# One stage in place of two: half of the output tiles placed inside the turns of the last scan block

## The chip, the cores and the metric

The kernel runs on one core of a Trainium2 chip. TensorE (PE, with PEld for its weight loads), VectorE (DVE), ScalarE (ACT) and GpSimd (POOL) each work through an instruction list of their own, in order; SyncE (SP) issues the transfers. They wait for one another on semaphores, which the kernel sets and waits for by hand. The metric is the device time in microseconds, lower is better.

## The reference

Two layers over 2 x 1024 tokens of width 512; between the branches stand layer norms `(x - m) / sqrt(v + eps)`.

```python
# layer 0: rotary causal attention of 32 heads, then a dense layer whose rows and columns are
# masked by a softmax over 64 centroids
# layer 1, first half: selective scan of 1024 channels, 16 states each, over the tokens
dA  = jnp.exp(dt_t[..., None] * A)
dBx = dt_t[..., None] * B_t[:, None, :] * x_t[..., None]
h   = dA * h + dBx
y   = jnp.einsum('bdn,bn->bd', h, C_t)      # plus D * x, gated by silu(z), then out_proj_w
# layer 1, second half: a base product, and the two best of 8 experts as low-rank products
# (rank 16), weighted by the softmax of the two best gate values, times 2.0
```

After the scan, each token takes the product with `out_proj_w`, a layer norm and the sum with its residual; a second layer norm, the gate and base products and the sum with the bias; a third layer norm and the last sum.

## The kernel before, in words

Four stages run one after the other: `attention_stage`, `dense_stage`, `scan_stage`, `out_stage`. Each is a block with a barrier at its end, and `clear` zeroes the stage's semaphores on SP, one instruction each, before the next begins.

`scan_stage` goes over four blocks of 512 tokens (`k` = 0 to 3) and in each over eight channel tiles of 128 (`m` = 0 to 7). One pair (k, m) is a **turn**, and a turn has sixteen **steps**, one for each state n. In a step ACT writes `exp(dt*A)` to a bank of the PSUM (L1326), DVE runs the recurrence over the 512 tokens (L1483, tile `hs`), POOL multiplies the state by the token's C (L1383, tile `hc`), and PE adds that to the turn's sum with an identity product (L1161, `add_state`). The drive `dbx` of twelve states comes from DVE, two at a time (L1457), that of the other four from POOL (L1371). At step 2 DVE closes the sum of the turn before it (L1440, `gate`, tile `yo`), which SP stores to DRAM. POOL makes the next turn's `u_sb` at step 11 (`take_u`, L1362), from the step sizes that DVE finishes at step 10 (`steps`, L1432); ACT copies it to the PSUM at step 15 (`copy_u`, L1277). The rings tie the engines together: a scan waits for the `hc` four states back, an `hc` for the `add_state` eight back. In blocks 0 to 2 the turns also project the next block's inputs and run its convolution (`tap`, L1424); block 3 has no next block, so its turns lack that work.

`out_stage` then loads the scan's output again and works on sixteen tiles of 128 tokens. One pass of its loop does, on PE, tile i's product with `out_proj_w` (L1653, eight matmuls, each recorded as two), the turning of tile i-1 (L1662), of the low-rank part of tile i-2 (L1669), its base product (L1673, L1675), and the gate product of tile i-1 (L1684). DVE takes the statistics of three layer norms a tile (L658, L660), applies them (L1796, L1803, L1811), adds the bias (`result`, L1745) and picks and mixes the two experts in some ten small operations (`pick` L1735 to L1740, `mixture` L1750 to L1767). ACT has only the two small operations of a layer norm's root (L651, L653) and the copies out of the PSUM (L1704, L1710); POOL has the two sums (L1723, L1728).

## Time and profile before

| what | value |
|---|---|
| median of 3 runs | 2285.04 us (2284.85 to 2286.21) |
| the profiled execution, its own time | 2285.66 us |
| its span, first to last instruction | 2283.9 us |
| mean granted TensorE clock | 0.940 of 2.4 GHz |
| busy over the span: PE, DVE, ACT, POOL | 85%, 74%, 51%, 43% |

An engine's busy share over the span is a mean over four stages with different limits, so what counts for a change in the last two stages is read from these alone. Times in the rows are microseconds from the span's start.

### The profile page before, as it was taken

To read this page: it belongs to the slowest core of one execution; us is meant where nothing else is said; L and a number is where in the kernel's file an instruction comes from. 1 tells how busy PE (TensorE), PEld (TensorE's weight loads), DVE (VectorE), ACT (ScalarE), POOL (GpSimd) and SP (SyncE) were. 2 spreads that over 40 slices of the span, in tenths; PEclk is the share of its full clock that TensorE was granted. 3 is DMA by queue.
4 is the path that set the end of the run, shared out by engine and by line. 5 is a ranking of instruction groups with operands and counts; after the bars stand their busy time and mean duration, and the time that the engine had idled before them with its cause. 6 is when DMAs were issued, how large, how long until landed. Compare 5 with 4: busy or idle time off the path is not lost. (4 is left out here: it accounts for less than half of the span.)

```text
span 2283.9 us, 29490 instructions
## 1 busy us (share of the span) xinstructions
PE 1931.1 (85%) x7500; PEld 815.3 (36%) x7500; DVE 1692.8 (74%) x2531; ACT 1169.0 (51%) x2435; POOL 986.3 (43%) x775
## 2 busy tenths in 40 slices
PE   5699999899999569857888888888898777758997
PEld 3244444344443135423333233333333222214543
DVE  5578678477677037574899989998999899963554
ACT  3166566565665423146677666666766654431111
POOL 1000000000000011120799989998999889961211
PEclk9799999999999779979999999999999898989999
DMA  4353253352350352022400040004000300013210
GB/s 153 70 89 77 51 89 72 58 89 52 58 94 7 72 148 67 5 73 75 181 29 28 19 181 21 26 28 176 28 28 23 152 16 9 9 48 146 86 67 28
DMA packets 89158, 155.66 MB, mean 68 GB/s; under 512 B 14703, under 2 KB 52335, under 8 KB 84288
## 3 DMA queue, kind: packets, MB, share of 16 engines
q1 hardware_dynamic: 89023, 154.08, 25.1%
q8 instruction: 59, 0.97, 0.2%
q14 instruction: 76, 0.61, 0.1%
HBM read 119.47 MB, written 34.08 MB: 67 GB/s over the span
## 5 line engine op out<-in xcount | busy, mean ns | idle before, releaser
L1383 POOL TENSOR_TENSOR hc<-hs,work 128x512 f32<-128x512 f32 x512 | 671.0, 1331 | 87.0 <-DVE hs L1483 78.8
L1161 PE MATMUL ps<-hc,identity 128*128 128x512 f32 x1024 | 549.0, 644 | 112.7 <-POOL hc L1383 103.0
L1326 ACT ACTIVATE ps<-dts,na 128x512 f32<-128x512 f32 x512 | 346.9, 684 | 208.1 <-DVE hs L1483 206.2
L520 ACT ACTIVATE probs<-ps 128x512 f32<-128x512 f32 (+1 forms) x608 | 316.0, 577 | 242.6 <-PE ps L430 148.4
L1161 PEld LDWEIGHTS ps<-hc,identity 128*128 128x128 f32 x1024 | 184.2, 198 | 459.9 <-POOL hc L1383 318.1
L1483 DVE TENSOR_TENSOR_SCAN hs<-ps,state,dbx 128x512 f32<-128x512 f32 x256 | 317.8, 1275 | 15.2 <-ACT ps L1326 11.4
L1483 DVE TENSOR_TENSOR_SCAN hs<-ps,dbx 128x512 f32<-128x512 f32 x256 | 305.0, 1212 | 13.4 <-ACT state L1282 5.6
L636 POOL TENSOR_TENSOR t_sin<-q_swap,cos_sin 128x512 f32<-128x512 f32 x32 | 41.6, 1300 | 615.1 <-DVE q_swap L557 615.1
L594 DVE TENSOR_REDUCE mx<-ps 128x1 f32<-128x512 f32 (+3 forms) x432 | 271.3, 666 | 34.5 <-PE ps L394 19.0
L394 PE MATMUL ps<-k,q 96*128 96x512 bf16 (+3 forms) x768 | 228.7, 340 | 18.6 <-DMA q<-split_parts 10.4
L1457 DVE TENSOR_TENSOR dbx<-ps,work 128x1024 f32<-128x1024 f32 x192 | 231.5, 1206 | 12.0 <-ACT ps L1277 12.0
L594 DVE TENSOR_REDUCE nm<-ps 128x1 f32<-128x384 f32 (+3 forms) x176 | 105.9, 640 | 162.1 <-PE ps L397 160.8
L427 PE MATMUL ps<-q,k 99*128 99x512 bf16 (+3 forms) x768 | 211.1, 329 | 15.9 <-DMA q<-m_parts 6.2
L361 PE MATMUL ps<-xnT,w 128*128 128x512 f32 (+1 forms) x384 | 202.7, 621 | 12.1 <-DMA w<-in_w_qkv 5.3
L441 PE MATMUL ps<-probs,va 128*32 128x512 f32 (+3 forms) x1536 | 160.0, 499 | 5.2 <-ACT probs L520 4.7
L1371 POOL TENSOR_TENSOR dbx<-u_sb,work 128x512 f32<-128x512 f32 x128 | 162.4, 1269 | 0.0
L394 PEld LDWEIGHTS ps<-k,q 96*128 96x128 bf16 x768 | 75.8, 100 | 173.6 <-DVE mx L594 90.5
L819 POOL TENSOR_TENSOR work<-x_sb,up 128x512 f32<-128x512 f32 x16 | 20.2, 1263 | 263.8 <-DVE up L853 263.8
L1653 PE MATMUL ps<-t_wo,t_y 128*128 128x512 f32 x256 | 114.3, 601 | 21.5 <-DMA t_y<-y_d 21.5
L1139 PE MATMUL ps<-scan_in,wzr 128*128 128x512 f32 x256 | 131.1, 607 | 0.0
L1125 PE MATMUL ps<-scan_in,wxr 128*128 128x512 f32 x256 | 116.9, 600 | 2.7 <-ACT scan_in L1343 2.7
L427 PEld LDWEIGHTS ps<-q,k 99*128 99x128 bf16 x768 | 73.0, 98 | 115.9 <-ACT probs L520 58.5
(178 smaller groups left out, 2410.8 us busy)
## 6 DMA issues: line engine op xcount, KB each, us to landing
work<-bc_d SPq DMA_DIRECT2D x32, 1024.0 KB, 10.3
split_parts<-parts SPq DMA_DIRECT2D x32, 384.0 KB, 5.4
k<-split_parts SPq DMA_DIRECT2D x96, 128.0 KB, 4.6
q<-split_parts SPq DMA_DIRECT2D x96, 128.0 KB, 4.4
wxr<-in_w_in SPq DMA_DIRECT2D x32, 256.0 KB, 2.7
wzr<-in_w_in SPq DMA_DIRECT2D x32, 256.0 KB, 2.6
y_d<-yo SPq DMA_DIRECT2D x32, 256.0 KB, 2.1
t_y<-y_d SPq DMA_DIRECT2D x4, 2048.0 KB, 10.0
```

The lines of the kernel that those rows point to most:

```text
L361: mm = pe.matmul(pr_ps, w3[:, par, w, k, :], xnT[:, k, tokens(base, tb)], start=(k == 0), stop=(k == KC - 1))
L394: mm = pe.matmul(bank[:, y * w:y * w + w], q6[0:QK, head, i * P:i * P + P], k6[0:QK, head, BLK * p:BLK * p + w], start=True, stop=not diag)
L427: mm = pe.matmul(slot[:, y * w:y * w + w], k6[:, head, j * P:j * P + P], q6[:, head, hi - w:hi], start=True, stop=not diag)
L441: mm = pe.matmul(o_ps[VW * h:VW * h + VW, lo:hi], va[:, j, VW * h:VW * h + VW], probs[:, j % 2, h, lo:hi], start=(j == 0), stop=(n in COPY ...
L520: act.activation(probs[:, j % 2, h:h + heads, hi - w:hi], st_ps[u % SLOTS][:, 0:heads * w].rearrange("p (x n) -> p x n", x=heads), ACT.Exp ...
L594: dve.tensor_reduce(out, bank[:, 0:heads * w].rearrange("p (x n) -> p x n", x=heads), AX.X, ALU.max, negate=True).then_inc(a.max_rd, 1)
L1161: pe.matmul(ps[:, PY, :], keep.ident[:], hc[:, n % HC_RING, :], start=False, stop=(n == NS - 1)).then_inc(s.ys, 1)
L1326: act.activation(ps[:, PDA + DA_SLOT[n], :], dts[:, par, :], ACT.Exp, scale=col(na, m, n)).then_inc(s.da, 1)
L1371: pool.tensor_tensor(dbx[:, n % RING, :], u_sb[:], bcb[:, n, :], ALU.mult).then_inc(s.dbp, 1)
L1383: pool.tensor_tensor(hc[:, n % HC_RING, :], hs[:, n % RING, :], bcb[:, NS + n, :], ALU.mult).then_inc(s.hc, 1)
L1457: dve.tensor_tensor(dbx[:, n % RING:n % RING + 2, :], u.unsqueeze(1).broadcast_to([P, 2, BLK]), bcb[:, n:n + 2, :], ALU.mult).then_inc(s.d ...
L1483: dve.tensor_tensor_scan(hs[:, n % RING, :], ps[:, PDA + DA_SLOT[n], :], dbx[:, n % RING, :], 0.0 if zero_start else col(state, m, n), ALU ...
```

## The change

`out_stage` is gone, and its work stands in `scan_stage`. Tiles 0 to 7 (blocks 0 and 1, whose scan output has long been stored) ride along with turns 0 to 7 of block 3: each engine's `out_beside(m, n)` puts pieces of tiles m, m-1 and m-2 at chosen steps of turn m. Tiles 8 to 15 follow the last turn in a loop like the old one, in the same block. The eight turns of block 3 are written out where a hardware loop held six of them. To find room, the work uses tiles that block 3 has done with (`work`, `scan_in`, `wxr`, `wzr`, `acc`, `pad`, `xw`, `xw_one`), and the output weights are loaded near the end of block 2. The scan's output is loaded again a token tile at a time, in pieces of 512 bytes, instead of four tiles at once. The applying of the three layer norms moves from DVE (one operation each) to ACT (three more operations each, `norm`). All semaphores are cleared once, at the end.

```diff
+NT = B * ST
+WITH_SCAN = MT
+LAST = NB - 1
+ALL_STATES = NB * MT * NS
...
+            if k == LAST:
+                for m in range(MT):
+                    turn(k, m, m % 2)
+                return
...
+                    if last and k == LAST - 1:
+                        out_weights()
...
+                    if k == LAST:
+                        if m == 0:
+                            sp.wait_ge(s.pz, NB * MT)
+                            sp.dma_start(bb, base_b.rearrange("(a n) -> a n", a=1).broadcast_to([P, D])).then_inc(o.bb, 16)
+                            sp.wait_ge(s.xw_sel, NB * MT)
+                            sp.dma_start(wu, w_up).then_inc(o.w2, 16)
+                            load_x(0)
+                        if m + 1 < WITH_SCAN:
+                            load_y(m + 1)
+                        if m >= 2:
+                            store_out(m - 2)
+                        if m + 1 < WITH_SCAN:
+                            load_x(m + 1)
...
+                def out_weights():
+                    sp.wait_ge(s.pz, LAST * MT)
+                    for c in range(KC):
+                        sp.dma_start(xnT[:, c, 0:LAST * BLK].rearrange("p (i n) -> p i n", n=D),
+                                     w_tail[c * LAST * P:(c + 1) * LAST * P, :].rearrange("(i p) n -> p i n", p=P)).then_inc(o.w, 16)
+                    sp.dma_start(wgl[:], w_gate_low.rearrange("(c p) n -> p c n", p=P)).then_inc(o.w2, 16)
...
+                    sp.dma_start(y_buf(t), y_out[t // TB, :, :, t % TB * P:t % TB * P + P]).then_inc(done, 16)
...
-                sp.wait_ge(i1.store, 16 * NB)
+                sp.wait_ge(s.dbx, NB * MT * (NS - NPD))
+                sp.wait_ge(s.dbp, NB * MT * NPD)
+                for t in range(WITH_SCAN, LAST * TB):
+                    load_y(t)
+                sp.wait_ge(s.hc, ALL_STATES)
+                for t in range(WITH_SCAN, NT):
+                    load_x(t)
                 store(NB, 0, 0)
-                for q in y_store:
-                    sp.wait_ge(q, 16 * NB * MT // 2)
+                for t in range(LAST * TB, NT):
+                    load_y(t)
+                for t in range(WITH_SCAN - 2, NT):
+                    store_out(t)
...
+                def base(t, c):
+                    if c == 0:
+                        if t < WITH_SCAN - 1:
+                            pe.wait_ge(o.lev, t + 1)
+                        elif t != WITH_SCAN:
+                            pe.wait_ge(o.bs, t if t < WITH_SCAN else t - 1)
+                    if c < KC:
+                        pe.matmul(ps[:, base_bank(t), :], xT_buf(t)[:, c * P:c * P + P], w_rows(MT + c), start=(c == 0), stop=False)
+                    else:
+                        pe.wait_ge(o.lev, t + 1)
+                        pe.matmul(ps[:, base_bank(t), :], lowT, wu, start=False, stop=True).then_inc(o.base, 1)
...
+                def out_beside(m, n):
+                    if n < MT:
+                        out_proj(m, n)
+                    t = m - 1
+                    if t >= 0:
+                        if n == 2:
+                            turn_out(t)
+                        if n == 5:
+                            gate_low(t)
+                        if n == 11:
+                            turn_low(t)
+                        for c in {13: (0,), 14: (1, 2), 15: (3, 4)}.get(n, ()):
+                            base(t, c)
...
+                for i in range(WITH_SCAN, NT + 2):
+                    if i < NT:
+                        for m in range(MT):
+                            out_proj(i, m)
+                    if i <= NT:
+                        turn_out(i - 1)
+                    if i - 2 >= WITH_SCAN - 1:
+                        turn_low(i - 2)
+                        for c in range(KC + 1):
+                            base(i - 2, c)
+                    if i <= NT:
+                        gate_low(i - 1)
...
+                def norm(cols, t, src, dst, sems, used, before):
+                    mv, ln, rs = cols
+                    ag_done, ln_done, rs_done, nm_done, cen_done, done = sems
+                    act.wait_ge(ag_done, t + 1)
+                    act.activation(ln, mv[:, 1:2], ACT.Ln, bias=LN_EPS).then_inc(ln_done, 1)
+                    act.wait_ge(ln_done, t + 1)
+                    act.activation(rs, ln, ACT.Exp, scale=-0.5).then_inc(rs_done, 1)
+                    act.wait_ge(rs_done, t + 1)
+                    act.activation(ln, mv[:, 0:1], ACT.Copy, scale=-1.0).then_inc(nm_done, 1)
+                    act.wait_ge(nm_done, t + 1)
+                    if used is not None and before >= 0:
+                        act.wait_ge(used, before + 1)
+                    act.activation(dst, src, ACT.Identity, bias=ln).then_inc(cen_done, 1)
+                    act.wait_ge(cen_done, t + 1)
+                    act.activation(dst, dst, ACT.Copy, scale=rs).then_inc(done, 1)
...
+                def out_beside(m, n):
+                    if n == 3 and m >= 1:
+                        norm_second(m - 1)
+                    if n == 7 and m >= 2:
+                        norm_third(m - 2)
+                    if n == 8 and m >= 1:
+                        out_turned(m - 1)
+                    if n == 12 and m >= 1:
+                        second_weight(m - 1)
+                    if n == NS - 1:
+                        norm_first(m)
+                        if m >= 1:
+                            low_turned(m - 1)
...
+                for i in range(WITH_SCAN, NT + 3):
+                    if WITH_SCAN - 1 <= i - 2 < NT:
+                        second_weight(i - 2)
+                    if WITH_SCAN - 2 <= i - 3:
+                        norm_third(i - 3)
+                    if i < NT:
+                        norm_first(i)
+                    if i <= NT:
+                        out_turned(i - 1)
+                    if WITH_SCAN - 1 <= i - 2 < NT:
+                        low_turned(i - 2)
+                    if i < NT:
+                        norm_second(i)
...
+                            if k == LAST and n == 7 and m >= 2:
+                                finish(m - 2)
+                            if k == LAST and n == 13:
+                                add_out(m)
...
+                def out_stats(which, t, src, st_done, ag_done):
+                    st, mv = st_cols(which, t)
+                    dve.bn_stats(st, src).then_inc(st_done, 1)
+                    dve.wait_ge(st_done, t + 1)
+                    dve.bn_aggr(mv, st).then_inc(ag_done, 1)
...
+                    dve.tensor_tensor(res_buf(t), ps[:, base_bank(t), :], bb, ALU.add).then_inc(o.bs, 1)
+                    dve.wait_ge(o.bs, t + 1)
+                    out_stats(3, t, res_buf(t), o.st3, o.ag3)
...
+                    dve.wait_ge(o.top, 3 * t + 3)
+                    dve.tensor_copy(idf[:, j, :], idx[:, j, 0:2]).then_inc(o.idx, 1)
+                    dve.wait_ge(o.wt, t + 1)
+                    dve.tensor_scalar(total[:, j:j + 1], second[:, j:j + 1], 1.0, None, ALU.add).then_inc(o.sum, 1)
+                    dve.wait_ge(o.sum, 5 * t + 1)
+                    dve.reciprocal(wt[:, j, 0:1], total[:, j:j + 1]).then_inc(o.sum, 1)
+                    dve.wait_ge(o.sum, 5 * t + 2)
+                    dve.tensor_tensor(wt[:, j, 1:2], second[:, j:j + 1], wt[:, j, 0:1], ALU.mult).then_inc(o.sum, 1)
+                    dve.wait_ge(o.idx, t + 1)
+                    dve.wait_ge(o.sum, 5 * t + 3)
+                    for i in range(2):
+                        dve.tensor_scalar(mix[:, j, i, :], eid[:], idf[:, j, i:i + 1], wt[:, j, i:i + 1],
+                                          ALU.is_equal, ALU.mult).then_inc(o.sum, 1)
+                    dve.wait_ge(o.sum, 5 * t + 5)
+                    dve.tensor_tensor(mix[:, j, 0, :], mix[:, j, 0, :], mix[:, j, 1, :], ALU.add).then_inc(o.mix, 1)
+                    dve.wait_ge(o.mix, t + 1)
+                    if t >= 1:
+                        dve.wait_ge(o.ltr, t)
+                    dve.scalar_tensor_tensor(low.rearrange("p (e r) -> p e r", r=RE),
+                                             low_banks(t)[0][:, NE:NE + NL].rearrange("p (e r) -> p e r", r=RE), SCALING,
+                                             mix[:, j, 0, :].unsqueeze(2).broadcast_to([P, NE, RE]),
...
+                def out_beside(m, n):
+                    if n == 0 and m >= 1:
+                        stats_second(m - 1)
+                    if n == 3 and m >= 2:
+                        result(m - 2)
+                    if n == 8 and m >= 1:
+                        pick(m - 1)
+                    if n == 11:
+                        if m >= 1:
+                            mixture(m - 1)
+                        stats_first(m)
...
-def out_stage(nc, ctx, ps, keep, x2_in, y_in, w_out, w_gate_low, w_base, base_b, w_up, expert_ids, out):
...
-        run(out_stage, nc, ps, namedtuple("keep", "ident")(ident), x2, y, t["w_out"], t["w_gate_low"], t["w_base"], t["L1_ffn_base_b"], t["w_up"],
-                  t["expert_ids"], out)
+            run(scan_stage, nc, ps, keep, work, xnT, small, t["w_in"], bc, x2, y, t["w_tail"], t["w_gate_low"],
+                t["L1_ffn_base_b"], t["w_up"], t["expert_ids"], out)
```

Where the instructions stand now is shown at three places, each in a full turn of block 3. On DVE, this is the last turn of before, whole but for its ends (`yo` is the gate at step 2, `hs` a scan, `dbx` a pair of drives):

```order
L1440 TENSOR_TENSOR yo<-ps,sz 128x512
L1483 SCALAR_TENSOR_TENSOR hs<-ps,state,dbx 128x512 x2
L1457 TENSOR_TENSOR dbx<-ps,work 128x1024
L1483 SCALAR_TENSOR_TENSOR hs<-ps,state,dbx 128x512 x2
L1457 TENSOR_TENSOR dbx<-ps,work 128x1024
L1483 SCALAR_TENSOR_TENSOR hs<-ps,state,dbx 128x512 x2
L1457 TENSOR_TENSOR dbx<-ps,work 128x1024
L1483 SCALAR_TENSOR_TENSOR hs<-ps,state,dbx 128x512 x4
L1457 TENSOR_TENSOR dbx<-ps,work 128x1024
L1483 SCALAR_TENSOR_TENSOR hs<-ps,state,dbx 128x512 x3
```

After, step 9 to step 11 of turn 3 (`dts` are the step sizes; the rows from `t_idf` to `xw_one<-ps,t_mix` are `mixture` of tile 2, the last row begins the first statistics of tile 3):

```order
L1882 TENSOR_TENSOR dbx<-ps,work 128x1024
L1908 SCALAR_TENSOR_TENSOR hs<-ps,state,dbx 128x512 x2
L1777 SCALAR_TENSOR_TENSOR dts<-ps,keep_rows 128x512
L1908 SCALAR_TENSOR_TENSOR hs<-ps,state,dbx 128x512
L1832 CAST t_idf<-t_idx 128x2
L1834 TENSOR_SCALAR total<-second 128x1
L1836 RECIPROCAL t_wt<-total 128x1
L1838 TENSOR_TENSOR t_wt<-second,t_wt 128x1
L1842 TENSOR_SCALAR t_mix<-eid,t_idf,t_wt 128x8 x2
L1845 TENSOR_TENSOR t_mix<-t_mix 128x8
L1849 SCALAR_TENSOR_TENSOR xw_one<-ps,t_mix 128x128
L1790 BN_STATS n_st<-ps 128x6
```

Eight small operations and a pair of statistics stand now between scan 11 and scan 12, where scan followed scan; `pick` of tile 2 stands likewise after scan 8, `result` of tile 1 with its statistics after scan 3, and the second statistics of tile 2 after scan 0.

On POOL, after, steps 2 to 13 of turn 3 (`scan_in` and `pad` hold the output tiles' sums):

```order
L1719 TENSOR_TENSOR hc<-hs,work 128x512 x6
L1689 TENSOR_TENSOR scan_in<-scan_in,pad 128x512
L1719 TENSOR_TENSOR hc<-hs,work 128x512
L1707 TENSOR_TENSOR dbx<-u_sb,work 128x512
L1719 TENSOR_TENSOR hc<-hs,work 128x512
L1707 TENSOR_TENSOR dbx<-u_sb,work 128x512
L1719 TENSOR_TENSOR hc<-hs,work 128x512 x2
L1698 TENSOR_TENSOR u_sb<-dts,xc 128x512
L1719 TENSOR_TENSOR hc<-hs,work 128x512 x2
L1683 TENSOR_TENSOR scan_in<-scan_in,acc 128x512
```

Two sums are new in each turn, after `hc` 7 (`finish`) and after `hc` 13 (`add_out`); the order of the rest stays.

On PE, after, the end of turn 4 and the beginning of turn 5 (`pad` is the turned tile of before, `wzr` holds a token tile of the scan's output, `xw_one` the low-rank part):

```order
L1349 MATMUL ps<-identity,xw_one 128x128
L1385 MATMUL ps<-hc,identity 128x512 x2
L1359 MATMUL ps<-scan_in,pad 128x512
L1385 MATMUL ps<-hc,identity 128x512
L1359 MATMUL ps<-scan_in,pad 128x512 x2
L1385 MATMUL ps<-hc,identity 128x512
L1359 MATMUL ps<-scan_in,pad 128x512
L1362 MATMUL ps<-xw,xw_one 128x512
L1385 MATMUL ps<-hc,identity 128x512
L1315 MATMUL ps<-scan_in,wzr 128x512 x3
L1325 MATMUL ps<-identity,acc 128x128 x4
L1418 MATMUL ps<-xc,skip 128x512
```

The base product of tile 3 stands between the `add_state` of steps 12 to 15 of its turn, and three products and the turning of tile 4 stand ahead of the next turn's `skip` product (L1418), where before L1161 was followed by L1192 alone.

## Rows read from the trace of the kernel before

**Rows 1.** The stages in windows: busy time by engine, granted clock, DMA.

```profile
1240.00:1820.00 580.00, 500.27 (x1032) 185.48 (x1030) 549.11 (x529) 381.94 (x771) 520.18 (x402) 0.96 0.17 64
1850.00:2037.00 187.00, 136.29 (x244) 45.93 (x244) 182.56 (x163) 89.22 (x144) 174.74 (x143) 0.91 0.03 10
2062.00:2258.00 196.00, 194.35 (x590) 97.43 (x590) 100.93 (x330) 30.71 (x133) 36.20 (x29) 0.99 0.21 78
```

**Rows 2.** The chain that ended last: start, us, what.

```profile
2062.13 15.90 PE ps L1653 x32
...
2093.81 6.87 PE ps L1653 x16
2100.67 0.44 PE ps L1662 x4
2101.22 3.44 PE ps L1673 x8
2104.66 0.86 PE ps L1675 x2
2105.51 0.93 PE ps L1684 x8
2106.44 6.87 PE ps L1653 x16
...
2245.41 6.88 PE ps L1653 x16
```

**Rows 3.** The timeline where the scan ends and the output stage begins.

```profile
2033.92 3.64 DVE L1483 TENSOR_TENSOR_SCAN hs<-ps,state,dbx 128x512 f32<-128x512 f32 x3
2041.47 0.34 SPq L1064 DMA_DIRECT2D y_d<-yo  x1
2047.91 0.40 SPq L1621 DMA_DIRECT2D t_wo<-in_w_out  x1
```

**Rows 4.** DVE's timeline, block 3, from one gate to the next.

```profile
1989.52 0.67 DVE L1440 TENSOR_TENSOR yo<-ps,sz 128x512 f32<-128x512 f32 x1
...
2003.48 2.46 DVE L1483 TENSOR_TENSOR_SCAN hs<-ps,state,dbx 128x512 f32<-128x512 f32 x2
...
2009.90 1.28 DVE L1483 TENSOR_TENSOR_SCAN hs<-ps,state,dbx 128x512 f32<-128x512 f32 x1 [0.48 <-ACT ps L1326]
...
2017.07 0.67 DVE L1440 TENSOR_TENSOR yo<-ps,sz 128x512 f32<-128x512 f32 x1
```

**Rows 5.** POOL's timeline in the same turn.

```profile
2004.56 2.49 POOL L1383 TENSOR_TENSOR hc<-hs,work 128x512 f32<-128x512 f32 x2
2007.01 1.26 POOL L1362 TENSOR_TENSOR u_sb<-dts,xc 128x512 f32<-128x512 f32 x1
2008.24 4.95 POOL L1383 TENSOR_TENSOR hc<-hs,work 128x512 f32<-128x512 f32 x4
```

**Rows 6.** DVE's timeline, the last two tiles of the output stage.

```profile
2268.15 0.17 DVE L1735 COPY logit<-ps 128x8 f32<-128x8 f32 x1 [5.05 <-PE ps L1684]
...
2268.78 0.67 DVE L1745 TENSOR_TENSOR t_res<-ps,bb 128x512 f32<-128x512 f32 x1
2269.37 0.16 DVE L1750 CAST t_idf<-t_idx 128x2 f32<-128x2 uint32 x1
...
2271.01 0.68 DVE L658 BATCH_NORM_STATS2 t_st<-t_res 128x6 f32<-128x512 f32 x1
...
2277.30 0.69 DVE L1745 TENSOR_TENSOR t_res<-ps,bb 128x512 f32<-128x512 f32 x1 [4.28 <-PE ps L1675]
2278.03 0.69 DVE L658 BATCH_NORM_STATS2 t_st<-t_res 128x6 f32<-128x512 f32 x1
2278.76 0.18 DVE L660 BATCH_NORM_AGGREGATE t_mv<-t_st 128x2 f32<-128x6 f32 x1
```

**Rows 7.** One DVE line of the dense stage, with its spread: min/median/max ns.

```profile
L862 DVE TENSOR_SCALAR hit<-ex,d_inv x16: 254/1290/1357, 851.9 to 960.1; 128x64 f32<-128x64 f32 x16
```

**Rows 8.** The timelines of POOL and DVE around one of them.

```profile
902.33 1.27 POOL L819 TENSOR_TENSOR work<-x_sb,up 128x512 f32<-128x512 f32 x1 [7.18 <-DVE up L853]
902.36 1.29 DVE L862 TENSOR_SCALAR hit<-ex,d_inv 128x64 f32<-128x64 f32 x1
```

**Rows 9.** Groups of ACT in block 3.

```profile
L1270 ACT ACTIVATE keep_rows<-keep_rows 128x512 f32<-128x512 f32 x6 | 3.8, 630 | 0.2
L1277 ACT ACTIVATE ps<-u_sb 128x512 f32<-128x512 f32 x6 | 3.6, 602 | 15.0 <-POOL u_sb L1362 15.0
```

**Rows 10.** Timelines of ACT and PE behind the last output product.

```profile
2253.49 0.20 ACT L653 ACTIVATE t_rs<-t_ln 128x1 f32<-128x1 f32 x1
2253.60 0.58 ACT L1704 ACTIVATE t_xnT<-ps 128x512 f32<-128x512 f32 x1
2254.08 0.27 ACT L1710 ACTIVATE t_lowT<-ps 128x128 f32<-128x128 f32 x1
2256.09 1.02 PE L1675 MATMUL ps<-wu,t_lowT 128*128 128x512 f32 x2
```

**Rows 11.** The page's list of transfers: KB each, us from issue to landing.

```profile
y_d<-yo SPq DMA_DIRECT2D x32, 256.0 KB, 2.1
t_y<-y_d SPq DMA_DIRECT2D x4, 2048.0 KB, 10.0
```

**Rows 12.** Groups of DVE and POOL in block 3, 1843 to 2037 us.

```profile
L1383 POOL TENSOR_TENSOR hc<-hs,work 128x512 f32<-128x512 f32 x114 | 142.3, 1271 | 13.4 <-DVE hs L1483 11.4 <-PE ps L1161 1.2
L1483 DVE TENSOR_TENSOR_SCAN hs<-ps,state,dbx 128x512 f32<-128x512 f32 x114 | 140.7, 1274 | 4.7 <-ACT ps L1326 2.7 <-DVE dbx L1457 1.5 <-issue 0.4
```

More of the change, by code:

```diff
@@ L948, in scan_weights, with scan_stage @@
                (w.dp[:], t["d_skip"]))
[L951 removed]
+def scan_stage(nc, ctx, ps, keep, work, xnT, weights_in, w_in, bc, x2_out, y_out, w_tail, w_gate_low, base_b, w_up, expert_ids, out):
     r = semaphores(nc, ctx, "r", "a neg dt_ones")
@@ L963, in scan_stage @@
     bc_load = [ctx.enter_context(nc.semaphore(f"m_bc{i}")) for i in range(NBC)]
+    o = semaphores(nc, ctx, "t", "w w2 bb y0 y1 x0 x1 x2 o st1 ag1 ln1 rs1 nm1 cen1 up x3 st2 ag2 ln2 rs2 nm2 cen2 xn tr ev gl top "
+                   "idx pick wt sum mix scl ltr lev base bs st3 ag3 ln3 rs3 nm3 cen3 up3 fin out0 out1 out2 out3")
+    y_tail = [ctx.enter_context(nc.semaphore(f"t_y{t}")) for t in range(WITH_SCAN, NT)]
+    x_tail = [ctx.enter_context(nc.semaphore(f"t_x{t}")) for t in range(WITH_SCAN, NT)]
+    out_store = (o.out0, o.out1, o.out2, o.out3)
     wx, wz, y_store = (s.wx0, s.wx1), (s.wz0, s.wz1), (s.y0, s.y1)
@@ L999, in scan_stage @@
         up, xn = hs[:, 0:2, :], dbx[:, 0:2, :]
+        wgl = sb("wgl", [P, KC, NE + NL])
+        eid = sb("eid", [P, NE])
+        logit, top8 = sb("logit", [P, 2, NE]), sb("t_top", [P, 2, 8])
+        idx, idf = sb("t_idx", [P, 2, 8], mybir.dt.uint32), sb("t_idf", [P, 2, 2])
+        gap, total, second = sb("gap", [P, 2]), sb("total", [P, 2]), sb("second", [P, 2])
+        wt, mix = sb("t_wt", [P, 2, 2]), sb("t_mix", [P, 2, 2, NE])
+        wu = xw[:].rearrange("p m n -> p (m n)")
+        low, lowT = xw_one[:, 0, :], xw_one[:, 1, :]
@@ L1052, in turn @@
                         load(k, m + 1, 1 - par)
+                    if last and k == LAST - 1:
+                        load_y(0)
                     if scans and from_on(k * MT + m, 1):
@@ L1149, in step_sizes @@
                         px_read(q + MT)
+                    if not isinstance(q, int) or q <= LAST * MT:
+                        pass
+                    elif q > LAST * MT + 1:
+                        pe.wait_ge(o.ev, q - LAST * MT - 1)
                     if first:
@@ L1404, in _ @@
                     turns(pool, k, turn)
+                for i in range(WITH_SCAN, NT + 3):
+                    if i - 3 >= WITH_SCAN - 2:
+                        finish(i - 3)
+                    if i < NT:
+                        add_out(i)
             @block.vector
@@ L1534, in _ @@
                     turns(dve, k, turn)
+                stats_second(WITH_SCAN - 1)
                 gate(NB * MT - 1, MT - 1, 1)
-        clear(nc, (*r, *i1, *s, *bc_load))
+                dve.wait_ge(s.hc, ALL_STATES)
+                for i in range(WITH_SCAN, NT + 3):
+                    if WITH_SCAN - 1 <= i - 2 < NT:
+                        pick(i - 2)
+                    if WITH_SCAN - 2 <= i - 3:
+                        result(i - 3)
+                    if WITH_SCAN - 1 <= i - 2 < NT:
+                        mixture(i - 2)
+                    if i < NT:
+                        stats_first(i)
+                        stats_second(i)
+        clear(nc, (*r, *i1, *s, *bc_load, *o, *y_tail, *x_tail))
 def keeps(k):
```

409 lines of the change are left out of this document (171 added, 238 removed).

## The prediction

> **What bounds the kernel now.** I read the stages in windows first. In blocks 0 to 2 of the scan and in block 3 DVE works 95% and 98% of the time and POOL 90% and 93%, PE 86% and 73%; in the output stage PE works 99% of its window and POOL 18% [rows 1]. So the two stages have different limits, and the change lays PE's stage over one where DVE and POOL are full.
>
> The chain of waits says the same of the output stage: from the first product at 2062.13 to the last one's end at 2252.29 it is PE alone, a tile every 12.63 us (6.87 + 0.44 + 0.11 + 3.44 + 0.86 + 0.93; start to start 2106.44 - 2093.81) [rows 2]. The first tiles run slower: two tiles' products take 15.90 us there, 13.74 later. Between the last scan's end at 2037.56 and the first product PE stands 24.6 us: gate, store, barrier, clears, weights and the loading of y [rows 3]. In block 3 a turn takes 27.55 us from gate to gate, and DVE's only wait of size in it is 0.48, ahead of scan 15 [rows 4]; over seven turns the scans waited 4.7 us in all [rows 12]. POOL is late by turns: when scan 11 is through at 2004.66, it has just begun one `hc` and owes another and `u_sb` [rows 4, 5].
>
> **What goes.** (1) The gap of 24.6 us shrinks to the way from the last scan to the gate. POOL's `hc` 13, `add_out`, `hc` 14 and 15 take 1.23 each (4.95 for four [rows 5]) from scan 13's end, that is 2.6 after the last scan; PE's two base products and last `add_state` behind them 2.4, the gate 0.67: about 5.6. That is -19.0. The first y tile is sent for when the last drives are done, some 9 us ahead of its product. A tile is 512 KB, and 2048 KB landed in 10.0 [rows 11], so 2.5 to, at four times that for the small pieces, 10 us: at most about 1 late.
>
> (2) Eight tiles in place of sixteen. The first pass has no base product, but a hole while tile 8's norm goes through ACT ahead of tile 7's gate product: about 11.4. Then six passes of 12.63 and 6.87 to the end of the last product: 94.1 for 190.2, so -96.1. Does ACT keep up, now that it applies the norms? From the product's end to the copied low-rank part: statistics 0.69 and 0.18, three small operations of 0.20, two wide ones of 0.60 and 0.63, copies of 0.58 and 0.27 [rows 6, 9, 10], some 0.2 of gaps: 3.75. PE wants it after 0.44 + 0.11 + 3.44 = 3.99 [rows 2]. It fits by 0.2 us, and PE stays the bound. The hole costs granted clock as the first tiles show (15.90 for 13.74, at most 2.2): +1.5.
>
> (3) The end, 31.6 us from the last product. `result` now takes its statistics (0.9) ahead of `mixture`, twice on the way out: +1.8. The last norm takes four ACT operations more and one DVE operation less: +0.9. The clears: from the store at 2041.47 to 2047.91 are 6.4 us, 2.1 of them the landing [rows 3, 11], so 4.3 for 68 clears with their barrier; 134 come at the end now: +8.5. Together +11.2.
>
> **What block 3 has to take in.** Durations are the output stage's [rows 6]: `result` with statistics 2277.30 to 2278.94, 1.64; two more statistics 1.8; `pick` 0.63; `mixture` 1.64. That is 5.7 us of DVE a turn. Turn 0 has 0.9, turn 1 lacks `result`: 4.1, six turns have 5.7: 39.2. The wait of 0.48 ahead of scan 15 goes six times, because `u_sb` is ready before the longer step 11 ends: 36.3. DVE is full, so nothing hides this.
>
> (4) The dispute is over small operations beside a busy POOL. One line of the dense stage is a small DVE operation that sometimes meets a POOL sum: 0.254 us at its shortest, 1.290 in the middle [rows 7]. The one at 902.36 began 0.03 after a sum and ended 0.05 after it [rows 8]: it waited for the whole of it. In the output stage `pick` and `mixture` never met that; in block 3 POOL has 25.8 us of work a turn (21 operations of 1.23) plus two sums, 28.3. Seven of the moved operations are like L862, from SBUF to SBUF, or take two SBUF operands: `gap`, `t_idf`, `total`, `t_wt`, twice `t_mix` and their sum. Bounds: nothing, since an operation on 1 to 8 elements may be spared; or all seven wait 1.04, 7.3 us a turn, 51 in seven turns. I go step by step. `gap` after scan 8 meets the end of `finish` or `hc` 7, 0.6 to 0.9. At scan 11 POOL owes three operations, 3.7 us [rows 5]; as each of the `mixture` operations waits for the one ahead of it, one POOL operation slips in at a time, until POOL has nothing left, for it needs scan 12. So `mixture` ends some 0.9 after POOL runs dry, 4.7 in place of 1.64: +3.1. Together 3.9, seven times: +27.5.
>
> The Trainium skill, "SBUF — State Buffer", section "Who interferes with whom", has a rule for this: a DVE instruction in a two-port mode, or with two SBUF inputs, and a GpSimd instruction that reads SBUF block each other for the whole of the first. The rows 7 and 8 agree with it; by the rule taken alone the sum keeps its 27.5, and without it loses them.
>
> The other engines have room. PE's turn: 18 products of 0.86 (half of 16 recorded in 6.87) now, and 13 more, with 0.44, 0.11 and 0.93: 28.1 of 36.6 us. ACT does three norms of 2.1 and 1.1 of copies on top of 48% [rows 1]. Two waits are new in line: PE's base product, with `add_state` 13 to 15 queued behind it, waits for `norm_first` and the low-rank copy, 2.4 after the statistics of step 11; eight products later, at 9.3, the sum is ready, and DVE comes to the gate only at 12.5 (seven scans, three pairs, one pair of statistics). And the factor of scan 15 stands behind `norm_first` and `copy_u`: 3.7, when DVE gets there at 4.7. SP's queue: the weights' 3.4 MB go out early in block 2's last turn, where DMA is busy 17% [rows 1], ahead of the state's broadcast by a turn and a half; y, x and the stores of a tile go out at the gate and are wanted a turn later.
>
> **Sum.** -19.0 - 96.1 + 1.5 + 11.2 + 36.3 + 27.5 = -38.6. The profiled span is 2283.9, so 2245.3; the median lies 1.1 above that span: 2246.
>
> **The rivals.** A: the small operations are spared POOL's lock. For it: they are 1 to 8 elements wide, and no row shows such a one beside POOL. Against: 64 elements waited in full. 27.5 less: 2219. B: heavier waits, all seven in full, or ACT's 0.2 us in the tail is not there (a pass of 13.6 adds 7), or POOL's delay reaches the gate: 2256 to 2275. C, slower: PE falls to the lower clock in block 3. At 1.2 GHz a turn's 28.1 us become 56.2, 19.6 over my 36.6, seven times: +137, 2383. It decides when a turn passes 42 us (102 us of gain over seven turns, on 27.55), that is when the granted clock over block 3 is under 0.67. For it: the clock is 0.91 there, lower than elsewhere, since PE pauses. Against: the blocks with 86% PE have 0.96, and the change fills the pauses [rows 1]. D: the tiles do not ride along, a turn growing by a tile's whole 12.6 because one engine's queue waits on another's in a ring: +89 instead of 64, 2271. The margins above speak against it.
>
> **How the numbers follow.** Forecast with the waits, 2232 to 2256: 0.58. A: 0.2. B and D: 0.16. C: 0.04. Less than 0.2% either way, which is about what a measurement here cannot tell from nothing: 0.01, and 0.01 for slower by something else. Faster 0.94. The range goes from A with a slightly cheaper end, 2214, to seven full waits a turn, 2270.
>
> **What would show it.** In the profile after: turns 2 to 6 of 36 to 37 us from gate to gate, the eight tail products 12.6 apart; `t_mix`, `t_wt` and `t_idf` at 0.8 to 1.3 us beside POOL in block 3 and at 0.16 to 0.29 in the tail (A: short in both); DVE still 95% busy in block 3; about 5.6 us from the last scan to the next product; a granted clock of 0.9 or more there. I am wrong if turns take 33 (A), or over 40 with PE or ACT named as what scans wait for.

## The result and the profile after

The changed kernel takes 2248.61 us (median of 4 runs, 2248.47 to 2250.22), the kernel before 2284.94 beside it: a ratio of 0.9839, 95% interval 0.9825 to 0.9854, so 36 us less. The forecast was 2246.0. The profiled execution took 2248.62 us, its span is 2246.8, its mean granted clock 0.943.

The same stages in windows, kernel after: block 3 from its first scan to its last one's end, the gap up to the first product of the tail, the products of the tail, and the end behind the last of them (columns as in [rows 1]).

```profile
1814.24:2098.13 283.89, 243.86 (x567) 104.66 (x566) 270.95 (x329) 156.59 (x302) 222.10 (x179) 0.91 0.16 54
2098.13:2105.35 7.22, 6.44 (x14) 2.46 (x13) 1.57 (x4) 2.05 (x5) 2.67 (x3) 0.95 1.13 314
2105.35:2202.40 97.05, 93.68 (x280) 46.58 (x281) 36.66 (x140) 47.89 (x125) 17.71 (x14) 0.98 0.17 56
2202.40:2246.80 44.40, 21.41 (x57) 10.06 (x55) 10.29 (x39) 11.99 (x32) 5.05 (x4) 0.76 0.06 22
```

The middle two rows are what the change gains: 7.2 us where 24.6 stood [rows 3], 97.05 where the products of sixteen tiles took 190.2 [rows 2]. The first and the last are what it pays. Block 3 took 222.0 us before (first scan at 1815.55, last one's end at 2037.56), the end 31.6. In block 3 DVE is busy 95% of the time (270.95 of 283.89) and PE 86%: DVE is still what a turn is made of.

The chain that ended last, kernel after, its tail:

```profile
2105.35 7.15 PE ps L1315 x16
2116.29 2.18 PE ps L1341 x8
2118.47 7.37 PE ps L1315 x16
...
2129.83 0.98 PE ps L1362 x2
...
2144.49 6.87 PE ps L1315 x16
...
2157.25 6.87 PE ps L1315 x16
```

It reads like [rows 2] (L1315 is what L1653 was there, L1362 what L1675 was), with two differences. From product to product it is 12.76 us (2157.25 - 2144.49), not 12.63, and the low-rank product takes 0.98 where it took 0.86: it waits 0.12 for ACT, whose wide operations are these in the tail:

```profile
L1547 ACT ACTIVATE work<-work,n_rs 128x512 f32<-128x512 f32 x18 | 13.0, 722 | 0.6
L1545 ACT ACTIVATE work<-ps,n_ln 128x512 f32<-128x512 f32 x6 | 4.1, 688 | 0.2
```

And the first pass, with a hole ahead of its gate product, takes 13.1 us from product to product (2105.35 to 2118.47).

Groups of DVE in block 3, kernel after:

```profile
L1842 DVE TENSOR_SCALAR t_mix<-eid,t_idf,t_wt 128x8 f32<-128x8 f32 x14 | 9.2, 701 | 0.8
L1823 DVE TENSOR_TENSOR gap<-t_top 128x1 f32<-128x1 f32 x7 | 7.0, 1006 | 0.2
L1838 DVE TENSOR_TENSOR t_wt<-second,t_wt 128x1 f32<-128x1 f32 x7 | 6.5, 928 | 0.2
L1832 DVE CAST t_idf<-t_idx 128x2 f32<-128x2 uint32 x7 | 6.1, 867 | 0.0
L1785 DVE TENSOR_TENSOR yo<-ps,sz 128x512 f32<-128x512 f32 x8 | 5.4, 676 | 2.6 <-PE ps L1385 2.6
L1845 DVE TENSOR_TENSOR t_mix<-t_mix 128x8 f32<-128x8 f32 x7 | 1.2, 167 | 0.2
L1834 DVE TENSOR_SCALAR total<-second 128x1 f32<-128x1 f32 x7 | 1.0, 140 | 0.0
```

The same lines in the tail, where POOL is idle four fifths of the time:

```profile
L1842 DVE TENSOR_SCALAR t_mix<-eid,t_idf,t_wt 128x8 f32<-128x8 f32 x18 | 4.4, 288 | 1.0
L1838 DVE TENSOR_TENSOR t_wt<-second,t_wt 128x1 f32<-128x1 f32 x9 | 1.4, 159 | 0.3
L1823 DVE TENSOR_TENSOR gap<-t_top 128x1 f32<-128x1 f32 x9 | 1.4, 158 | 0.3
L1832 DVE CAST t_idf<-t_idx 128x2 f32<-128x2 uint32 x9 | 1.2, 135 | 0.0
```

Four of the forecast's seven operations grow in block 3: over seven turns `gap` by 5.9 us (7 x 0.848), `t_idf` by 5.1, `t_wt` by 5.4, `t_mix` by 5.8 (14 x 0.413; it is the first of each two that grows, to 1.12 us, the second takes its 0.28). That is 22.2 us in all. `total`, the second `t_mix` and the sum of the halves (L1845) don't grow. And the gate (`yo`) has a new wait, 2.6 us for PE in four of the turns; before, it waited for nothing in block 3.

What such a wait is made of shows in the timeline of one mixture, kernel after, DVE first, then POOL:

```profile
1943.17 0.96 DVE L1832 CAST t_idf<-t_idx 128x2 f32<-128x2 uint32 x1
1944.05 0.14 DVE L1834 TENSOR_SCALAR total<-second 128x1 f32<-128x1 f32 x1
1944.42 0.93 DVE L1838 TENSOR_TENSOR t_wt<-second,t_wt 128x1 f32<-128x1 f32 x1
1945.45 1.32 DVE L1842 TENSOR_SCALAR t_mix<-eid,t_idf,t_wt 128x8 f32<-128x8 f32 x2
1946.81 0.17 DVE L1845 TENSOR_TENSOR t_mix<-t_mix 128x8 f32<-128x8 f32 x1
...
1942.84 2.49 POOL L1719 TENSOR_TENSOR hc<-hs,work 128x512 f32<-128x512 f32 x2
1945.28 1.27 POOL L1698 TENSOR_TENSOR u_sb<-dts,xc 128x512 f32<-128x512 f32 x1
```

POOL has three operations to do, and three DVE operations each end where one of them ends: `t_idf` at 1944.1, in the middle of the two `hc`; `t_wt` at 1945.3, at the end of the second; the first `t_mix` at 1946.5, with `u_sb`. Then POOL has nothing left, and the last operations run at their own speed. The whole takes 4.04 us (to the start of the statistics at 1947.21), where the forecast had 4.7. It is 4.04 in six of the seven turns. In the last it is 3.40, because `t_idf` comes there 0.3 us before the end of a POOL operation and takes 0.32.

### The profile page after: what moved, and what is told of

It reads as the page before. It is cut to its first block and busy times, and to the rows that moved or that the text cites. A ratio compares the mean times of both kernels' runs of the same rounds, so it can differ in the third digit from the quotient of the medians.

```text
span 2246.8 us, 28903 instructions
## 1 busy us (share of the span) xinstructions
PE 1921.2 (86%) x7500; PEld 817.6 (36%) x7500; DVE 1685.8 (75%) x2483; ACT 1242.4 (55%) x2578; POOL 988.4 (44%) x775
## 5 line engine op out<-in xcount | busy, mean ns | idle before, releaser
L397 PE MATMUL ps<-mask_b,ident_b 128*128 128x128 bf16 x512 | 103.6, 228 | 0.0
```

## The experiments

The kernels ran in three groups, each beside the kernel before. A difference to the changed kernel is given as that of the two ratios to before, times 2285 us; beside it stands what the trace has from block 3's first scan to the last instruction, 432.6 us in the changed kernel, since what lies ahead of block 3 moves by 2 to 5 us from one execution to the next.

**The small operations spared.** In the riding tiles no small operation keeps two SBUF inputs or goes from SBUF to SBUF with more than one column.

```diff
-dve.tensor_tensor(gap[:, j:j + 1], top8[:, j, 1:2], top8[:, j, 0:1], ALU.subtract)
+dve.tensor_scalar(gap[:, j:j + 1], top8[:, j, 1:2], top8[:, j, 0:1], None, ALU.subtract)
...
-dve.tensor_copy(idf[:, j, :], idx[:, j, 0:2])
+for i in range(2):
+    dve.tensor_copy(idf[:, j, i:i + 1], idx[:, j, i:i + 1])
...
-dve.tensor_tensor(wt[:, j, 1:2], second[:, j:j + 1], wt[:, j, 0:1], ALU.mult)
+dve.tensor_scalar(wt[:, j, 1:2], second[:, j:j + 1], wt[:, j, 0:1], None, ALU.mult)
...
-    dve.tensor_scalar(mix[:, j, i, :], eid[:], ...)
+    dve.tensor_scalar(halves(t, i), eid[:], ...)          # ps bank 7 for t < 7
+dve.tensor_copy(mix[:, j, 1, :], halves(t, 1))
-dve.tensor_tensor(mix[:, j, 0, :], mix[:, j, 0, :], mix[:, j, 1, :], ALU.add)
+dve.tensor_tensor(mix[:, j, 0, :], halves(t, 0), mix[:, j, 1, :], ALU.add)
```

> In the tiles that ride with block 3, no small operation of pick and mixture has two SBUF inputs or goes from SBUF to SBUF with more than one element: gap and t_wt take their second number as a per-partition scalar, the cast of the indices is two operations on one column, both halves of the mixture are written to PSUM, one is copied back and the sum reads one operand from PSUM. Two operations more a tile, the same chain of waits. Theory (the small operations wait for a whole POOL operation): the 0.7 to 1.1 us that gap, t_idf, t_wt and t_mix take in block 3 fall to 0.13 to 0.3, about 3.3 us a turn, so some 20 to 24 us less than after, 2225 to 2229, turns of 32.5 to 33. Rival (it is the number of small operations in a chain, each with its wait, that costs): nothing falls, two operations more cost 0.3 a turn, 2249 to 2251.

Measured: 2223.59 us, ratio 0.9734 (0.9718 to 0.9750), 24.0 us less than the changed kernel; in the trace 23.2 less. DVE's groups in block 3, this kernel:

```profile
L1846 DVE TENSOR_SCALAR ps<-eid,t_idf,t_wt 128x8 f32<-128x8 f32 x14 | 3.3, 284 | 0.8
L1823 DVE TENSOR_SCALAR gap<-t_top 128x1 f32<-128x1 f32 x7 | 1.5, 214 | 0.2
L1842 DVE TENSOR_SCALAR t_wt<-second,t_wt 128x1 f32<-128x1 f32 x7 | 1.5, 213 | 0.2
L1836 DVE CAST t_idf<-t_idx 128x1 f32<-128x1 uint32 x14 | 1.3, 138 | 0.0
```

The same results by operations of another form, two more of them, and the waits are gone: 0.14 to 0.28 us each beside a POOL that does the same work. It is not the number of operations, nor their chain of waits. The gates of the middle turns stand 32.8 us apart, as expected. The window of block 3 says what else went:

```profile
1811.51:2072.94 261.43, 232.19 (x568) 98.82 (x567) 250.39 (x343) 156.62 (x302) 221.46 (x179) 0.98 0.18 58
```

22.5 us less than the 283.89 above; DVE's busy time fell by 20.6, and the gate's 2.6 us of waits for PE are none here. The granted clock of the block rose from 0.91 to 0.98.

**Three small operations more, in two forms.** Behind `pick`, in turns 1 to 7; nothing uses what they write.

```diff
+for i in range(3):
+    dve.tensor_tensor(junk[...], top8[:, j, 1:2], top8[:, j, 0:1], ALU.subtract)         # first kernel
+    dve.tensor_scalar(junk[...], top8[:, j, 1:2], top8[:, j, 0:1], None, ALU.subtract)   # second kernel
+    dve.wait_ge(o.dum, 3 * t + i + 1)
```

> Three small operations more behind pick in turns 1 to 7, 128x1 with two SBUF inputs, each waiting for the one before it; their result is used by nothing. Theory (each waits for the POOL operation that is running): at step 8 POOL has an hc and finish or take_u queued, so up to three operations slip in, 0.3 to 1.2 us each, 1.5 to 3.5 a turn: 10 to 24 us more than after, 2259 to 2273. Rival (small operations cost their own 0.15 to 0.2 us): 3 to 4 us more, 2252 to 2253.

> The same three operations more behind pick in turns 1 to 7, 128x1, but with one SBUF input and the second number as a per-partition scalar; their result is used by nothing. Theory (only two SBUF inputs, or a copy in a fast mode, wait for POOL): 0.13 to 0.17 us each, 0.5 a turn, 3 to 4 us more than after, 2252 to 2253. Rival (every small DVE operation beside a busy POOL waits): as with two inputs, 10 to 24 us more.

Measured: with two SBUF inputs 2266.55 us, ratio 0.9920 (0.9905 to 0.9935), 18.5 more than the changed kernel (trace 17.1); with one 2256.04, ratio 0.9875 (0.9858 to 0.9892), 8.2 more (trace 7.4). Their groups, the first kernel's and then the second's:

```profile
L1828 DVE TENSOR_TENSOR junk<-t_top 128x1 f32<-128x1 f32 x21 | 16.5, 787 | 0.5
```

```profile
L1828 DVE TENSOR_SCALAR junk<-t_top 128x1 f32<-128x1 f32 x21 | 4.3, 206 | 0.5
L1786 DVE TENSOR_TENSOR yo<-ps,sz 128x512 f32<-128x512 f32 x8 | 5.5, 686 | 4.0 <-PE ps L1386 4.0
```

The same subtraction of the same two numbers costs 0.787 us in one form and 0.206 in the other: the theory holds for the operation. The 0.787 is a mean of two kinds. Three of them in the timeline, first kernel, DVE and then POOL:

```profile
1940.52 2.58 DVE L1828 TENSOR_TENSOR junk<-t_top 128x1 f32<-128x1 f32 x3
...
1940.38 1.27 POOL L1720 TENSOR_TENSOR hc<-hs,work 128x512 f32<-128x512 f32 x1
1941.61 1.27 POOL L1708 TENSOR_TENSOR dbx<-u_sb,work 128x512 f32<-128x512 f32 x1
```

The first ends with `hc` (1.16 us), the second with `dbx` (1.20), and the third, with POOL idle, takes 0.16. Over the 21 of them, 13 took 1.15 to 1.20 us and 8 took 0.16. The 21 of the other form each ran inside one POOL operation and took 0.18 to 0.22. The kernel with the short ones lost twice what was expected, though: 4.8 us are the operations, 1.4 the gate's waits (4.0 where 2.6 stood), and about 1 is spread over gaps that I did not follow further. That a longer stretch between two scans starves POOL and PE, and that this has a price of its own, is not shown by these two runs; the experiment with the low-rank copy comes back to it.

**Block 3's norms back on DVE.** One part of the change undone: ACT computes the roots, DVE applies them at steps 13, 1 and 5; the tail stays.

```diff
-                    if n == 3 and m >= 1:
-                        norm_second(m - 1)
-                    if n == 7 and m >= 2:
-                        norm_third(m - 2)
+                    if n == 2 and m >= 1:
+                        root_second(m - 1)
+                    if n == 5 and m >= 2:
+                        root_third(m - 2)
+                    if n == 13:
+                        root_first(m)
...
+                    if n == 1 and m >= 1:
+                        apply_second(m - 1)
+                    if n == 5 and m >= 2:
+                        apply_third(m - 2)
+                    if n == 13:
+                        apply_first(m)
```

> One part undone: in block 3's turns the three layer norms are applied by DVE again (subtract the mean, times the root) at steps 13, 1 and 5, and ACT computes only the roots; the tail keeps them on ACT. Theory (DVE is what a turn is made of): 0.8 + 0.55 + 0.55 us a turn and up to two waits for POOL more, 2 to 3.7 us a turn, 13 to 27 us more than after, 2262 to 2276. Rival (ACT's wide norm operations, on which PE's base product and the gate wait, set the turn): the waits of the gate for PE go, and the time is the same or lower, 2240 to 2249.

Measured: 2260.19 us, ratio 0.9883 (0.9864 to 0.9903), 10.1 more than the changed kernel (trace 9.4). The sign is the theory's, the size is under its bounds. DVE's groups for the three norms, this kernel:

```profile
L1841 DVE TENSOR_SCALAR acc<-ps,n_mv,n_rs 128x512 f32<-128x512 f32 x8 | 6.3, 787 | 0.0
L1841 DVE TENSOR_SCALAR acc<-scan_in,n_mv,n_rs 128x512 f32<-128x512 f32 x7 | 3.7, 523 | 0.0
L1841 DVE TENSOR_SCALAR pad<-pad,n_mv,n_rs 128x512 f32<-128x512 f32 x6 | 3.1, 524 | 0.0
```

13.1 us of new work, none of it with a wait for POOL, and the gate waits for nothing in this kernel, 2.6 us less. Why didn't the two norms from SBUF to SBUF wait, beside a POOL that is busy? One of them in the timeline, this kernel, DVE and then POOL:

```profile
1965.80 0.52 DVE L1841 TENSOR_SCALAR acc<-scan_in,n_mv,n_rs 128x512 f32<-128x512 f32 x1
...
1965.96 1.49 POOL L1738 TENSOR_TENSOR hc<-hs,work 128x512 f32<-128x512 f32 x1 [0.61 <-DVE hs L1951]
```

Here DVE came first, by 0.16 us, because the scan that ends at 1965.8 is also what releases POOL's `hc`. DVE ran in its 0.52, and POOL's operation took 1.49 in place of 1.27. It is so in all thirteen of these norms (1.48 to 1.49); beside the eight that read the PSUM (0.787) the `hc` takes its usual 1.27. So it isn't always DVE that pays: in these rows whoever starts second does. The Trainium skill says so, "SBUF — State Buffer", section "Who interferes with whom": which of the two blocks is decided by the order of issue and not by the form of the operation. The timelines shown agree with that, the mixture's for one order and this one for the other.

**The tail's norms back on DVE.** The same edit in the loop behind the scan, block 3 as changed.

```diff
-                        norm_first(i)
+                        root_first(i)            # ACT; norm_second and norm_third likewise
...
                         stats_first(i)
+                    if WITH_SCAN - 2 <= i - 3:
+                        apply_third(i - 3)
+                    if i < NT:
+                        apply_first(i)           # DVE
                         stats_second(i)
+                        apply_second(i)
```

> In the eight tiles behind the scan the three layer norms are applied by DVE, as in the kernel before; ACT computes only the roots; block 3 keeps them on ACT. Theory (ACT's chain overruns PE's 3.99 us by little, so a tile takes 12.75 for 12.63, and the third norm on ACT costs 0.9 at the end): tiles 12.63 apart, the hole of 3.4 us ahead of tile 7's gate product shorter, the end 0.5 to 0.9 shorter: 2 to 4 us less than after, 2245 to 2247. Rival (the 12.75 are PE's clock or the order of its instructions): spacing stays, 0 to 1 us less.

Measured: 2244.87 us, ratio 0.9817 (0.9803 to 0.9832), 5.0 less than the changed kernel, with intervals that overlap; the trace has 5.4 less, more than the 2 to 4 expected. The chain, this kernel:

```profile
2106.92 7.15 PE ps L1315 x16
...
2117.34 6.87 PE ps L1315 x16
...
2129.97 6.87 PE ps L1315 x16
...
2142.61 6.87 PE ps L1315 x16
```

12.64 and 12.63 from product to product (2142.61 - 2129.97 and 2129.97 - 2117.34), and a first pass of 10.4 in place of 13.1. From the first product to the last one's end it is 93.1 where the changed kernel has 97.05, and the end is 1.3 shorter: ACT's chain was the limit, as the theory said, and the first pass was the largest part, 2.7.

**No clears at the end.** All 134 left out.

```diff
-        clear(nc, (*r, *i1, *s, *bc_load, *o, *y_tail, *x_tail))
```

> The clears of 134 semaphores at the very end are left out, nothing else. Theory (they are work at the end of the path, 54 ns each): 7 to 8.5 us less than after, 2240 to 2242. Rival (they run beside the last store's landing and the end of the program): 0 to 2 us less.

Measured: 2242.53 us, ratio 0.9810 (0.9797 to 0.9824), 6.6 less than the changed kernel, a little under the bounds; in the trace 8.0 less, 0.06 us for each. They are on the path, as the theory had it.

**The low-rank copy first.** Step 15 of a turn, on ACT.

```diff
                     if n == NS - 1:
-                        norm_first(m)
                         if m >= 1:
                             low_turned(m - 1)
+                        norm_first(m)
```

> At step 15 of a turn ACT copies the low-rank part that PE's base product waits for ahead of the first norm, not behind it. Theory (the base product starts 2 us late and its tail makes the gate wait): the gate's waits for PE, 2.1 us over six turns, go, 2 to 4 us less than after, 2245 to 2247. Rival (the drives of the next turn and scan 15's factor stand behind the same ACT queue, so the wait only moves): 0, or some us more.

Measured: 2249.67 us, ratio 0.9846 (0.9832 to 0.9859): no difference from the changed kernel (trace 0.4 more), and the gate waits the same 2.6 us. The theory falls. The timeline of one turn's end, this kernel, ACT first and then PE:

```profile
1984.10 0.28 ACT L1566 ACTIVATE xw_one<-ps 128x128 f32<-128x128 f32 x1 [3.75 <-PE ps L1349]
...
1983.73 0.33 PE L1349 MATMUL ps<-identity,xw_one 128*128 128x128 f32 x1 [2.07 <-DVE xw_one L1849]
1983.89 1.02 PE L1385 MATMUL ps<-hc,identity 128*128 128x512 f32 x2
1987.11 2.07 PE L1385 MATMUL ps<-hc,identity 128*128 128x512 f32 x2 [2.19 <-POOL hc L1719]
1988.97 1.91 PE L1359 MATMUL ps<-scan_in,pad 128*128 128x512 f32 x2
```

The copy is done at 1984.4, where the changed kernel has it at 1986.75, and the base product (L1359) starts at 1988.97 all the same (1988.88 there). In PE's queue an `add_state` stands ahead of it, which waits 2.19 us for POOL's `hc`, and POOL waits for the scan that comes behind the mixture. And behind the two pauses PE's products take 2.07 for two that took 1.02 before: the lower of its two clock levels. The granted clock is at that level from 1986.3 to 1993.2. In the kernel with spared operations PE's longest wait at this place is 1.33 us, and its products stay near 1.02:

```profile
1939.18 1.13 PE L1385 MATMUL ps<-hc,identity 128*128 128x512 f32 x2 [1.33 <-POOL hc L1719]
1940.14 1.02 PE L1359 MATMUL ps<-scan_in,pad 128*128 128x512 f32 x2
```

So the gate's wait is a child of the mixture's waits: they starve POOL, and POOL PE; PE falls to the lower level for some 7 us, and its sums come late for the gate. With block 3's norms on DVE the same pauses and the same fall are in the trace (2.07 and 2.19 us, then the lower level from 1991.4 to 1998.3), but DVE comes later to the gate and waits for nothing.

**The scan's clears beside the tail.** Part of the 134 moved up into SP's queue. The expectation counted 74; in the trace it is 67 that moved and 67 that stayed.

```diff
                 for t in range(WITH_SCAN - 2, NT):
                     store_out(t)
+                    if t == WITH_SCAN + 1:
+                        for q in (*r, *i1, *(q for q in s if q is not s.dts), *bc_load):
+                            sp.sem_clear(q)
...
-        clear(nc, (*r, *i1, *s, *bc_load, *o, *y_tail, *x_tail))
+        clear(nc, (s.dts, *o, *y_tail, *x_tail))
```

> The clears of the semaphores that only loading and scan use, all but the step sizes' one, are moved from the end of the program to SP's queue behind the store of the tenth tile, while the tail is running; 60 clears stay at the end. Theory (a clear is 0.06 us of SP's time, and only those behind the last store are on the path): some 74 of 134 clears leave the path, 4 to 5 us less than after, 2243.5 to 2245. Rival (the end is the barrier and the store's landing): 0 to 1 us less.

Measured: 2245.75 us, ratio 0.9821 (0.9807 to 0.9834), 4.1 less than the changed kernel (trace 3.8 less). With overlapping intervals the time alone would not settle it; the size is what 67 clears of 0.06 give (4.0), and in the traces the stretch from POOL's last sum to the end is 6.4 us in place of 10.5.

**Put together, twice.** First the spared operations, the low-rank copy first and no clears; then the spared operations, the tail's norms on DVE and the early clears, with nothing left out. The edits are those above.

> The small operations spared as in the first experiment, the low-rank copy ahead of the first norm, and no clears at the end. If the three costs are separate, their gains add up: 20 to 24 and 2 to 4 and 7 to 8.5, 2212 to 2220. If one hides behind the other (DVE faster, then PE or ACT sets the turn), 2222 to 2235.

> Put together what helped, with nothing of the program left out: the small operations of the riding tiles spared (24 us), the norms of the eight tiles behind the scan on DVE (5), the scan's clears in SP's queue beside the tail (4 to 5). If they are separate: 2213 to 2217. If the tail's norms on DVE and the cheaper turns share a cost (the hole ahead of the first pass, which the higher clock of block 3 shortens already): 2217 to 2220.

Measured: 2217.65 us, ratio 0.9700 (0.9687 to 0.9714), and 2218.48, ratio 0.9704 (0.9691 to 0.9718). The gains add up: 24.0, 6.6 and nothing of the copy make 30.6, and 31.8 came; 24.0, 5.0 and 4.1 make 33.1, and 30.8 came, with 32.3 in the trace for a sum of 32.4 there. The 2218.48 lie in the range given for a shared cost; but the kernel before took 2287.2 beside it, not 2285, and it is the trace that says that the gains are separate. The second is the one to keep: 68 us ahead of the kernel before, and 30 ahead of the change. Block 3 takes 261.44 us in it and the gap 6.11, as with the spared operations alone, and the end 39.6 (2216.7 - 2177.07). Its tail in a window, as above:

```profile
2083.98:2177.07 93.09, 91.44 (x280) 45.84 (x281) 49.33 (x167) 14.35 (x62) 16.22 (x13) 1.00 0.19 62
```

## Why the prediction was right, point by point

The sum was -38.6 against the profiled span, and the spans differ by 37.1. That it came so near is in part luck. The gap, the tail and the end each came out about 1.5 us longer than forecast and block 3 1.9 shorter (61.9 for 63.8), 2.8 in all; and block 3 begins 1.3 us earlier than before (1814.24 for 1815.55), which no term had and which is within what that part moves from one execution to the next. The terms, in its order:

- **(1) The gap**, 5.6 forecast, 7.2 measured. With a granted clock of 0.98 in block 3 it is 6.1: about 1.1 of the miss is PE's base products and sums at the lower clock level, which the forecast had at full speed. They make PE begin its second base product 1.1 us behind the last scan's end (2099.26 for 2098.13), where in the kernel with spared operations it begins with it (2072.95 for 2072.94). The loading of y is not in it: its pieces of 512 bytes landed in 6.4 us in the median.
- **(2) The tail**, 95.6 with the hole's clock, 97.05 measured. "It fits by 0.2 us, and PE stays the bound" is the step that was wrong. The wide operations of ACT take 0.688 and 0.722 here, not the 0.60 and 0.63 taken from other ACT work, and the 0.2 were gone: 0.12 a pass too late, 0.6 us over five passes. The other 0.9 are in the first two passes, 13.1 and 13.3 us for 11.4 and 12.6 and the 1.5 of the clock. With the norms on DVE the tail takes 93.1, so keeping them on ACT costs 4 us, of which the forecast held 2.5.
- **(3) The end**, 42.8 forecast, 44.4 measured. The clears are worth 8.0, not 8.5. The last norm on ACT is 1.1, not 0.9: from the last `result` to POOL's last sum it is 3.93 us, and 2.84 with the norms on DVE. The rest was mis-sized: up to the last `result` it is 28.7 us where it was 25.0, 3.7 more and not 1.8. PE's last two base products take 2.0 of that, 6.51 and 5.29 us (from 2212.51 and 2224.92) where they took 4.83 and 4.99 (from 2261.50 and 2271.42), with a granted clock of 0.82 up to there and 0.86 before.
- **DVE's own work in block 3**, 36.3 forecast; 61.9 of growth less 22.2 of waits for POOL and 2.6 at the gate leave 37.1. This is a remainder, and it holds a wait that the forecast put at nothing. In turn 0 the scans wait 6.2 us for ACT (5.67 ahead of scan 10 and 0.57 ahead of scan 15) where they waited 3.06: ACT waits for PE's product of the step sizes (8.20 us, 5.59 before), and three products of tile 0 now stand ahead of that one in PE's queue. Without these 3.2 the remainder would be 33.9. The scan in question, before and after:

```profile
1835.59 1.28 DVE L1483 TENSOR_TENSOR_SCAN hs<-ps,state,dbx 128x512 f32<-128x512 f32 x1 [3.06 <-ACT ps L1326]
1836.88 1.28 DVE L1908 TENSOR_TENSOR_SCAN hs<-ps,state,dbx 128x512 f32<-128x512 f32 x1 [5.67 <-ACT ps L1632]
```

- **(4) The waits for POOL**, 27.5 forecast, 22.2 in the operations' own rows. The mechanism is shown from three sides: taken away by another form, it gives 24.0 back; the same subtraction, added in either form, costs 0.787 or 0.206; and the timeline has DVE's operations end with POOL's, one by one. The size was off in the mixture. `gap` grew by 0.85 us a turn, as forecast (0.6 to 0.9), the mixture to 4.04 and not 4.7. POOL owed 3.38 us as `t_idf` began (1943.17 to 1946.55), not 3.7, and the mixture ended 0.66 after POOL had run dry, not 0.9; and 3.7 and 0.9 make 4.6, not 4.7. The upper bound, all seven waiting, was far off, since three of them don't: `total` has one input of one column, and the second `t_mix` and the sum come when POOL has run dry or is about to.
- **What was not in the sum**: the gate's 2.6 us for PE. The forecast had given the base product 3.2 us of room, at full clock; at the lower level, behind pauses of 2 us, it has none in four of the turns.

Of the rivals, A (operations spared) is refuted for the kernel as changed, and the first experiment is what A would have been: 2223.6, where A said 2219. Of B, one part is real, ACT's missing 0.2, but 0.12 a pass and not a pass of 13.6, and another one faintly, POOL's delay reaching the gate, at 2.6 us. Rival C, PE at the lower clock, shows in its beginnings: 0.91 in block 3, 0.88 where three short operations were added and 0.86 with three long ones, never near the 0.67 from which it would decide. D did not happen, but for turn 0's wait: a riding tile cost 61.9 / 7 = 8.8 us of a turn, and 5.6 with the operations spared ((261.4 - 222.0) / 7), where in the tail it costs 12.8.

The turns were forecast at 36 to 37 us, and the gates of turns 2 to 6 stand 35.8 to 36.9 apart.

## What to carry to other kernels

A small DVE operation that moves beside a full POOL may cost what is left of the POOL operation that is running, here up to 1.2 us, and not its own 0.16: look first at its form (two SBUF inputs, or SBUF to SBUF with more than one column), because the same subtraction in another form took 0.2. Work that shifts from a full engine to one with room pays only where the first is the bound: the same move of the norms to ACT saved some 10 us in block 3 and cost some 5 in the tail. And where a wait seems to come from the order of one queue, look at what stands ahead in the other queue before it is reordered.

## What the runs showed of the hardware that was not expected

- **One column is spared.** From SBUF to SBUF, a cast of 128x2 takes 0.867 us in the mean beside POOL and one of 128x1 0.138; `total`, 128x1 with a constant, takes 0.140 beside one. That fits the Trainium skill, "VectorE: DVE Perf Modes", section "Mode 2×_2P — use both read ports for one tensor", which splits a tensor in two halves along its outermost dimension. No run here tried another odd width.
- **A wait of DVE can lower PE's clock.** In the changed kernel PE pauses once or twice a turn for 2.06 to 2.19 us from turn 1 on, and in every one of these turns the granted clock falls to the lower level, for 6.8 us where block 3's end doesn't cut it. In the kernel with spared operations the pauses are 1.33 us at most from turn 3 on, and it stays at the higher. Over block 3 that is 0.91 against 0.98; before, with seven pauses of 3.4 to 4.2 us, it was 0.90. The runs don't say what pause it takes: one of 2.07 alone was followed by the fall in turn 5 of the changed kernel, one of 2.04 alone was not in turn 2 of the other.
- **POOL pays as well.** Its `hc` took 1.48 to 1.49 us in place of 1.27 in all thirteen places where a DVE operation of 512 columns from SBUF to SBUF began 0.16 us ahead of it.
- **Clearing a semaphore costs 0.06 us** of SP's time, 8.0 us for 134 of them at the end of a program.
